# Sums before edge matmuls, one group and one increment for each slot, in the third layer's loop of a graph network

## The diff under test

In each slot TensorE makes the sums of slot n-2 first and the edge matmuls of slot n behind them. The whole has one increment, of `l2_pre`; `l2_sum` is not used on this path any more. The addition of slot m waits for `l2_pre` at m + 3, that is for the group of slot m + 2. In the last two slots the group has the sums alone. `pre_even` is `pre2` without the increment.

```diff
-                    dve.wait_ge(S("l2_sum"), m + 1)
+                    dve.wait_ge(S("l2_pre"), m + 3)
...
                     for k in range(SLOT):
                         ins = mm(ps[:, 4 + s % 2, 0:HID], L2E["oh"][:, s, k, :], L2E["act"][:, s, k, :], start=k == 0, stop=k == SLOT - 1)
-                    ins.then_inc(S("l2_sum"), 1)
+                    return ins
+
+                def pre_even(n, s, i):
+                    pe.wait_ge(S(f"l2_ea{s}"), i * 16 + 16)
+                    if not isinstance(n, int) or n >= 2:
+                        pe.wait_ge(S("l2_joined"), n - 1)
+                    for k in range(SLOT):
+                        ins = mm(ps[:, s % 2, k * HID:(k + 1) * HID], L2E["ea"][:, s, k, :], w_e[:, :], start=True, stop=True)
+                    return ins
+
+                def sum_and_pre(n, s, i):
+                    if not isinstance(n, int) or n >= 2:
+                        ins = sum_even(n - 2, (s - 2) % SLOTS)
+                    if not isinstance(n, int) or n < EVEN:
+                        ins = pre_even(n, s, i)
+                    ins.then_inc(S("l2_pre"), 1)
 
                 for n in range(2 * SLOTS):
-                    pre2(n, n % SLOTS, n // SLOTS, 1)
-                    if n >= 2:
-                        sum_even(n - 2, (n - 2) % SLOTS)
+                    sum_and_pre(n, n % SLOTS, n // SLOTS)
                 with pe.Fori(2, CYCLE // SLOTS) as i:
                     for s in range(SLOTS):
-                        pre2(i * SLOTS + s, s, i, 1)
-                        sum_even(i * SLOTS + (s - 2), (s - 2) % SLOTS)
+                        sum_and_pre(i * SLOTS + s, s, i)
 
                 def slot(c, j):
-                    if not isinstance(c, int) or c * CYCLE + j < EVEN:
-                        pre2(c * CYCLE + j, j % SLOTS, c * (CYCLE // SLOTS) + j // SLOTS, 1)
-                    if not isinstance(c, int) or c * CYCLE + j - 2 < EVEN:
-                        sum_even(c * CYCLE + (j - 2), (j - 2) % SLOTS)
+                    sum_and_pre(c * CYCLE + j, j % SLOTS, c * (CYCLE // SLOTS) + j // SLOTS)
```

## The program it belongs to

```python
def _L2_gnn_ref(x, edge_index, edge_attr, W1, b1, W2, b2, W3, b3, W4, b4):
    row, col = (edge_index[0], edge_index[1])
    h = jnp.concatenate([x[row], edge_attr], axis=1)
    h = jax.nn.relu(h @ W1 + b1)
    h = h @ W2 + b2
    agg = scatter_mean(h, col, x.shape[0])
    g = jnp.concatenate([x, agg], axis=1)
    g = jax.nn.relu(g @ W3 + b3)
    return g @ W4 + b4
```

## Baseline

| | |
|---|---|
| median time of 3 runs | 10005.22 us (10004.78 to 10007.91) |
| span of the profiled execution | 12939.9 us |
| mean granted clock of TensorE | 0.718 |
| busy in the profile: PE, PEld, DVE, ACT, POOL | 66%, 56%, 48%, 20%, 47% |
| gathers of the first layer (L758), of the third (L835) | 3125 and 3128, 945 and 948 ns each |
| 500 us from 10000 us on: PE, DVE, ACT, POOL busy | 385.93, 220.68, 58.40, 283.52 us, clock 0.67 |

### Its profile

The page is one execution under the profiler, slowest core; times in us unless marked ns, Lnnn a source line. Parts: engine busy times, 40 slices in busy tenths (PEclk is TensorE's granted clock), DMA queues, the critical chain, the costliest instruction groups (busy, mean ns, idle before and its releaser), DMA issues.

```text
span 12939.9 us, 217125 instructions
## 1 busy us (share of the span) xinstructions
PE 8498.5 (66%) x63586; PEld 7266.8 (56%) x63586; DVE 6149.8 (48%) x13020; ACT 2633.0 (20%) x6078; POOL 6080.9 (47%) x6411
## 2 busy tenths in 40 slices
PE   3454454444444445439999976677777777777778
PEld 3333333333333333328999975566666666666667
DVE  6555555556555665552012223444444444444445
ACT  2333333333333333320000001111111111111110
POOL 3555555555555555550000035555555555555553
PEclk8666666666666666669999975677767666766667
DMA  3444444444444444448999952333333333333346
GB/s 95 141 140 139 136 135 138 140 139 125 140 139 137 136 136 140 140 139 319 360 347 378 378 201 52 86 107 111 111 109 111 110 109 111 110 110 110 110 112 194
DMA packets 1111610, 1998.90 MB, mean 154 GB/s; under 512 B 424418, under 2 KB 833696, under 8 KB 1062577
## 3 DMA queue, kind: packets, MB, share of 16 engines
q1 hardware_dynamic: 879006, 1667.53, 38.3%
q0 software_dynamic: 205584, 317.44, 10.7%
q10 hardware_dynamic: 26626, 9.63, 0.3%
HBM read 1557.17 MB, written 436.69 MB: 154 GB/s over the span
## 4 chain that ended last, share of the span: by engine, by line
PE 36%; another core or an unknown queue 23%; issue 21%; DVE 13%; DVEq 3%; ACT 1%; DMA 1%; ACTq 0%; POOL 0%; SPq 0%; POOLq 0%
PE ps L2328 12%; PE ps L2492 4%; PE ps L2514 4%; PE ps L2206 4%; PE ps L2436 4%; DVE oh_hot L1432 3%; DVE oh L1311 2%; PE ps L2166 2%; PE ps L2178 2%; PE ps L2186 2%; DVE big L1427 1%; DVE l_part L1921 1%; PE ps L2195 1%; DVE big L1889 1%
## 5 line engine op out<-in xcount | busy, mean ns | idle before, releaser
L758 POOL DMA_INDIRECT rows<-q_table,idx x3125 | 2953.9, 945 | 2562.0 <-ACT idx L910 1596.0
L835 POOL DMA_INDIRECT rows<-r_table,idx x3128 | 2966.0, 948 | 2227.8 <-ACT idx L866 1312.6
L926 ACT CAST xh<-ps 128x784 f32 (+1 forms) x1568 | 1301.1, 830 | 3095.5 <-remote 1963.1
L2492 PE MATMUL ps<-act,oh 128*128 128x128 f32 x6256 | 1409.0, 385 | 733.6 <-issue 345.9
L1728 DVE TENSOR_TENSOR act<-ps,rows 128x512 f32<-128x512 f32 x782 | 539.1, 689 | 2759.8 <-remote 2241.8
L2492 PEld LDWEIGHTS ps<-act,oh 128*128 128x128 f32 x6256 | 1175.5, 276 | 918.7 <-issue 496.5
L2195 PE MATMUL ps<-ident,big 128*128 128x128 f32 x1564 | 471.1, 401 | 1856.4 <-issue 1855.0
L2328 PE MATMUL ps<-big,ring 128*128 128x192 bf16 x18144 | 1581.9, 246 | 12.8 <-DMA ring<-adjacency 12.3
L2328 PEld LDWEIGHTS ps<-big,ring 128*128 128x128 bf16 x18144 | 1549.5, 98 | 22.9 <-DMA ring<-adjacency 13.0
L2436 PE MATMUL ps<-w_e,ea 32*128 32x128 f32 x6256 | 1314.8, 356 | 269.2 <-issue 260.2
L2514 PE MATMUL ps<-big 128*128 (+1 forms) x8764 | 1260.6, 310 | 298.4 <-issue 275.9
(11 more groups left out here) (276 smaller groups left out, 8252.3 us busy)
## 6 DMA issues: line engine op xcount, KB each, us to landing
ring<-adjacency SPq DMA_DIRECT2D x202, 1792.0 KB
big<-adjacency SPq DMA_DIRECT2D x626, 448.0 KB, 7.8
ring<-adjacency SPq DMA_DIRECT2D x188, 1344.0 KB
adjacency<-xh SPq DMA_DIRECT2D x196, 896.0 KB
adjacency<-xh SPq DMA_DIRECT2D x196, 672.0 KB
rel_row<-edge_rel SPq DMA_DIRECT2D x391, 256.0 KB
scan_table<-big SPq DMA_DIRECT2D x391, 256.0 KB
big<-p_table SPq DMA_DIRECT2D x1564, 48.0 KB
```

The lines of the kernel that those rows point to most:

```text
L758: nc.gpsimd.indirect_dma_start(out=rows0[:, s, k, :], out_offset=None, in_=q_table, in_offset=bass.IndirectOffsetOnAxis(idx[:, s, k:k + 1] ...
L835: nc.gpsimd.indirect_dma_start(out=rows[:, s, k, :], out_offset=None, in_=r_table, in_offset=bass.IndirectOffsetOnAxis(idx[:, s, k:k + 1], ...
L926: nc.scalar.copy(adj_out[:, bass.ds(b % 2, 1), :, at:at + HALF_G * GROUP].rearrange("p o h (g j) -> p g (o h) j", j=GROUP), built[:, :, 0: ...
L2492: ins = mm(ps[:, 4 + s % 2, 0:HID], L2E["oh"][:, s, k, :], L2E["act"][:, s, k, :], start=k == 0, stop=k == SLOT - 1)
```

## On the chip

Change in run time: +0.45%.

The changed kernel takes 10050.69 us (10045.76 to 10055.19, 4 runs) against 10006.56 us (10004.78 to 10008.97, 4 runs): a ratio of 1.0045, 95% interval 1.0032 to 1.0057, 44 us slower. Its profiled execution has a span of 10046.4 us, so its waits are those of a timed run. The profile shown of before was drawn out to 12939.9 us. The kernel before was therefore profiled again (the first experiment, span 10003.5 us), and that second profile is the partner of the profile after from here on. "Join" is VectorE's addition of gathered rows and edge matmuls (L1728), "the addition" is that of the sums to the blocks of nodes (L1889).

What follows compares the result with a forecast made beforehand. GpSimd's gathers, 5.0 us a slot, were taken to set the pace; near 0 us of change plus perhaps 0.02 us a slot, 15 us in all, on 10005 us gave 10020 us, range 9940 to 10160 us.

Steps and rivals of the forecast that it cites:

- the sum behind the forecast: Whole third-layer loop: near 0 us of change, with perhaps 0.02 us a slot lost, 15 us in all.
- What bounds the loop: Third layer's loop: GpSimd's four gathers, 1.25 us apart, take 5.0 us a slot and run nearly back to back without the profiler.
- Its other number: Third layer's loop: TensorE's sums, edge matmuls and fourth-layer strips together fill 5.24 us a slot.
- the ring: Third layer, join to join: join 0.69, addition 0.61, sums 1.79, edge matmuls 1.65, together 4.74 us; with handing over 5.0 us.
- 0.3 us of handing over: Third layer, join to join: an estimated 0.3 us between engines, added to 4.74 us to give 5.0 us.
- its term of 0.02 us a slot: Third layer's slots: perhaps 0.02 us lost in each, 15 us in all.
- Four buffers of rows lie between a join and its refill: Third layer, after a late row: two joins move from 2.93 to about 5 us apart, but four row buffers precede the refill.
- The faster one: Third layer's slots: a handshake saved where TensorE limits, 0.1 us a slot, giving 9930 us; chance of faster 0.25.
- The slower one: Third layer's slots: a later second join holds up the next gathers about 0.2 us a slot, 10160 us; chance of slower 0.38.
- row waits of 7.23 us: Third layer: waits for gathered rows in the first profile, 7.23 us; the 10160 us case needs them without the profiler too.

Runs made afterwards that it cites:

- the first experiment: The kernel before, no edit, profiled again for waits like those of a timed run: 10005.35 us (one run), span 10003.5 us.

## Looking back

### Why the prediction was right, and in which step it missed

The forecast was 10020 us, slower rather than faster, within 9940 to 10160 us; measured were 10050.69 us against 10006.56 us, 44 us slower. The range, 155 us wide on the slower side, holds the result; the sum behind the forecast had 15 us, a third of the loss, and spread over all slots.

The main cause of the 44 us: in slots 0 to 95, where TensorE has no matmuls of the fourth layer and a granted clock of 0.51, the new order closes a ring from one join (VectorE's addition of gathered rows and edge matmuls) to the next, which takes 5.48 us where GpSimd's four gathers of a slot take 5.0 us.

**What bounds the loop: right for the kernel before.** The prediction said that GpSimd's gathers, 1.25 us apart and 5.0 us for the four of a slot, set the pace of the third layer without the profiler. In a profile of the kernel before whose span was 10003.5 us, the 3128 gathers start from 5951.9 to 9869.3 us, 1.253 us apart. In the changed kernel they start from 5948.5 to 9911.0 us: 45 us longer, the whole loss. So nothing outside the third layer's gathers moved. Its other number, 5.24 us of TensorE's work in a slot, is more than 5.0 us and would have made TensorE the limit; the prediction did not say why it would not. It came from the drawn-out profile, at a granted clock of 0.67 to 0.71. In the profile of normal length the same three groups fill 4.27 us a slot (2561.1 us over 600 slots from 6500 to 9500 us, clock 0.81).

**What the change costs: the ring was right, its length was not.** The prediction said that the join of slot n would now stand behind the sums (TensorE's one-hot products) of slot n-2 and the edge matmuls of slot n, and these behind an addition that VectorE makes after the join before, a ring that comes to about the pace of the gathers. This ring is the cause. At a granted clock of 0.51 (mostly 1.2 GHz) it takes 1.36 us (join, addition, handing over) + 2.01 us (sums) + 2.11 us (edge matmuls, handing back) = 5.48 us. The indices of the next gathers follow the join, so they come late. From 5970 to 6430 us a slot took 5.58 us (82 slots in 457.5 us) against 5.02 us before (91 slots in 456.5 us). With the new order in slots 0 to 95 alone the kernel took 10048.19 us, ratio 1.0042; with it in the other 686 alone, 10012.23 us, ratio 1.0007 with an interval of 0.9998 to 1.0017, which just takes in zero. With the new order everywhere but the two increments of before it took 10053.55 us, so the order alone makes the loss.

**The step that missed: one average for all 782 slots.** The prediction took the sums as 1.79 us and the edge matmuls as 1.65 us, means over 3000 us of the later part, and added up 4.74 us and 0.3 us of handing over. From a ring at just the pace of the gathers came its term of 0.02 us a slot, 15 us in all, for which no row was given. In place of this one term there are two: in the first 96 slots 42 us, 0.44 us a slot; in the others 6 us, 0.01 us a slot, not clear of zero (the interval ends at 17 us). At the low clock the two groups take 2.08 and 2.07 us. That clock could be read in the first profile of the kernel before, in the slots without the fourth layer (us, busy time and instructions of PE, PEld, DVE, ACT, POOL, then the granted clock of 0.52):

```profile
7600.00:8100.00 500.00, 308.05 (x1268) 270.04 (x1265) 175.46 (x600) 58.88 (x171) 301.14 (x313) 0.52 0.20 52
```

The prediction did not use it. That its ring came out as close to 5.0 us as it did is partly luck, two errors against each other: the 0.3 us of handing over was an estimate that no row gave, and the ring measured at 5.48 us is only 0.03 us longer than its bars (0.69 + 0.61 + 2.08 + 2.07 = 5.45 us).

**"Four buffers of rows lie between a join and its refill": true only for a single late join.** The prediction counted on this lead to take up a late join. Between 5950 and 6050 us GpSimd waited no more than 0.3 us before a gather, although 14 of 18 joins there already waited for edge matmuls; then the lead was used up: from 5970 to 6430 us 49 of 340 gathers came late, by 35 us together beyond the 0.3 us of issue. A buffer takes up one long slot, not a ring that is longer in every slot. That fits the loss: 0.56 us a slot (5.58 less 5.02) over the 78 slots behind those 18 is 44 us, an estimate. In the later part the clock is 0.78 to 0.81 and the buffers do take up the late joins: from 6500 to 9500 us 263 joins waited for edge matmuls, 464.8 us together, and no gather was held up by more than 0.3 us. That lead is also shorter than four slots seem to give: a gather's rows land about 11 us after its issue, and 2.24 us pass from a join to a gather that waited for the indices behind it (join at 6320.27 us, gather at 6322.51 us).

**The other sides.** The faster one had a saved handshake worth 0.1 us a slot, 9930 us, a price that no row gave. With one increment and the old order the kernel took 10007.31 us (ratio 1.0001, 0.9992 to 1.0011), so nothing is saved; in the chain that ended last of the kernel before, from 5970 to 6430 us, 59.1% are gathers and 37.4% their issue, and no instruction of TensorE is in it. The slower one, 10160 us, had a later join that holds up the next gathers by 0.2 us in each of the 782 slots, if row waits of 7.23 us were also there without the profiler. A later join that holds up the gathers is what happened, but from the ring and not from row waits, and by 0.44 us a slot in 96 slots only. In the profile of normal length of the kernel before, the longest wait of a join for rows between 5970 and 6430 us is 4.4 us, and it holds up no gather.

**The clock.** It isn't a given of the stretch. In the changed kernel TensorE was busy 347 us of 460 there, at a granted clock of 0.51; five matmuls more, whose results nobody uses, in each of the 96 slots raised the granted clock to 0.82 and took the time to 10010.59 us. The Trainium skill, "TensorE: Matmul & The Clock Gate", section "Part 1: The HAM clock gate", says that the throttled state is the default and activity releases it; the runs agree, with 0.51 without the filler and 0.82 with it. By that rule the changed order should hold up no gather where TensorE has enough matmuls. The later slots agree: from 6500 to 9500 us, at 0.78 to 0.81, no gather was held up by more than 0.3 us.

### What to carry to other kernels

When a reordering joins two groups that had separate partners, write down the ring that it closes, from one join to the next, and compare it with the pace of the bottleneck in each stretch with that stretch's own clock and durations, not with an average. Buffers hide a ring that is too long every time for some slots only (here about 18); what mended it was a shorter ring, by the old order (10007.31 us) or by a higher clock (10010.59 us). A saved increment of an engine that was not on the path saved nothing here, and the order can be turned without joining the increments, so the two are tried apart.

### What the runs showed of the hardware

- The same kernel had a profiled span of 12939.9 us once and 10003.5 us the second time, with like work on VectorE (6149.8 and 6195.5 us busy) and GpSimd (6080.9 and 6089.3 us). Waits had grown, and so had TensorE's busy time (8498.5 against 7802.2 us), at a mean granted clock of 0.718 against 0.815. The profile's own span beside the measured time is the first thing to compare.
- A gather of 128 rows of 512 bytes shows a bar of 0.94 us on GpSimd, but in the kernel before, with gathers 1.25 us apart, the transfers of this table (3128 gathers and the 49 stores that made it) land 11.1 us (median, 1.8 to 14.0) after their issue. The Trainium skill, "Perfetto Trace Analysis", section "Per-instruction lifecycle: what the profiler-reported window actually captures", says that the reported end of such a DMA is the end of writing its descriptors and not of the data's movement; the trace agrees, with 0.94 against 11.1 us.
- From 5970 to 6430 us TensorE had a granted clock of 0.51 with 347 us busy (changed kernel) and 0.50 with 385 us busy (kernel before). Five matmuls more in each slot raised it to 0.82, with 397 us busy, and made the changed kernel 40 us shorter (10010.59 against 10050.69 us).
